# Tail of a recommendation tower: z3's sum in column halves, parts of the MLP's first layer moved, the last x2 copied by rows

## The diff under test

`sum_z3` writes its 12 matmuls alternately to rows 0 to 63 and rows 64 to 127 of the bank, six each, so z3 becomes two partial sums; the MLP's first layer adds them by having z3's weights twice, one copy on each row half. z2 has a tile of its own and its own matmuls; the first layer is now 12 matmuls, not 8: the z1 ones of m = 0, 1 stand ahead of the last transposes, those of m = 2, 3 between the last interactions and z3's sum, the z2 ones behind that sum, the z3 ones last. z2's copies follow the interactions' copies. The last x2 is copied by ACT (rows 0 to 63) and DVE (rows 64 to 127) in one instruction each, instead of by ACT in two halves of the samples; both transposes wait for both copies.

```diff
-        mlp1_banks = [spread_ps[:, 0, 0], spread_ps[:, 0, 1], x1_ps[:, 0], spread_ps[:, 1, 0]]
-        mlp2_banks = [spread_ps[:, 1, 1], x2_ps[:, 1]]
-        y_bank = x1_ps[:, 1]
+        mlp1_banks = [x1_ps[:, 0], x1_ps[:, 1], spread_ps[:, 0, 0], spread_ps[:, 0, 1]]
+        mlp2_banks = [spread_ps[:, 1, 0], spread_ps[:, 1, 1]]
+        y_bank = x2_ps[:, 1]
...
-            (top1_z23[:], top1[HIDDEN:3 * HIDDEN, :]),
+            (top1_z2[:], top1[HIDDEN:2 * HIDDEN, :]),
+            (top1_z3[0:HIDDEN, :], top1[2 * HIDDEN:3 * HIDDEN, :]),
+            (top1_z3[HIDDEN:P, :], top1[2 * HIDDEN:3 * HIDDEN, :]),
...
-            return z23[HIDDEN:P, columns], z3_banks[c][HIDDEN:P, 0:PAIR_B]
+            return z3_halves[:, columns], z3_banks[c][:, 0:PAIR_B]
+
+        def x2_rows(u):
+
+            rows = slice(u * HIDDEN, (u + 1) * HIDDEN)
+            return (x2[rows, 1].rearrange("p b d -> p d b"),
+                    x2_ps[rows, 1, :].rearrange("p (d b) -> p d b", d=DIM))
...
-                pe.wait_ge(x2_copied, 2 * c + half + 1)
+                if c:
+                    pe.wait_ge(x2_rows_copied[0], 1)
+                    pe.wait_ge(x2_rows_copied[1], 1)
+                else:
+                    pe.wait_ge(x2_copied, half + 1)
...
-                for k in range(HALF_F):
-                    mm = nc.tensor.matmul(z3_banks[c][HIDDEN:P, 0:PAIR_B], w2_sb[:, k, :],
-                                          inter[:, k, c * PAIR_B:(c + 1) * PAIR_B],
-                                          start=(k == 0), stop=(k == HALF_F - 1))
+                for k in range(HALF_F // 2):
+                    for half in range(2):
+                        of = half * HALF_F // 2 + k
+                        mm = nc.tensor.matmul(z3_banks[c][half * HIDDEN:(half + 1) * HIDDEN, 0:PAIR_B], w2_sb[:, of, :],
+                                              inter[:, of, c * PAIR_B:(c + 1) * PAIR_B],
+                                              start=(k == 0), stop=(k == HALF_F // 2 - 1))
                 mm.then_inc(z3_made, 1)
+
+            def mlp1_z1(m):
+                nc.tensor.matmul(mlp1_banks[m][:, 0:SAMPLES], top1_z1_dense[:, m * P:(m + 1) * P], z1_dense[:],
+                                 start=True, stop=False)
...
+            pe.wait_ge(z1_reduced, PAIRS * D_STEPS)
+            pe.wait_ge(z3_copied[0], 1)
+            mlp1_z1(0)
+            mlp1_z1(1)
             transpose_groups(1, 0)
             transpose_groups(1, 1)
             pe.wait_ge(block_ready, 3)
             interact(2, range(CHUNK_G))
             interact(3, range(CHUNK_G // 2))
             interact(4, range(CHUNK_G // 2, CHUNK_G))
-            pe.wait_ge(z3_copied[0], 1)
+            mlp1_z1(2)
+            mlp1_z1(3)
             sum_z3(1)
-
-            pe.wait_ge(z1_reduced, PAIRS * D_STEPS)
+            pe.wait_ge(z2_copied, len(INTERACTIONS) - 1)
+            pe.wait_ge(z2_copied_by_dve, 1)
             for m in range(M1):
-                nc.tensor.matmul(mlp1_banks[m][:, 0:SAMPLES], top1_z1_dense[:, m * P:(m + 1) * P], z1_dense[:],
-                                 start=True, stop=False)
+                nc.tensor.matmul(mlp1_banks[m][:, 0:SAMPLES], top1_z2[:, m * P:(m + 1) * P], z2[:],
+                                 start=False, stop=False)
             pe.wait_ge(z3_copied[1], 1)
             for m in range(M1):
-                nc.tensor.matmul(mlp1_banks[m][:, 0:SAMPLES], top1_z23[:, m * P:(m + 1) * P], z23[:],
+                nc.tensor.matmul(mlp1_banks[m][:, 0:SAMPLES], top1_z3[:, m * P:(m + 1) * P], z3_halves[:],
                                  start=False, stop=True).then_inc(mlp1_made, 1)
...
-                z2_to, z2, inter_to, others = inter_places(n)
-                nc.vector.tensor_copy(z2_to, z2)
+                z2_to, of_z2, inter_to, others = inter_places(n)
                 nc.vector.tensor_copy(inter_to, others).then_inc(inter_copied[n], 1)
+                nc.vector.tensor_copy(z2_to, of_z2).then_inc(z2_copied_by_dve, 1)
...
+            dve.wait_ge(products_used, len(DVE_PAIRS))
+            dve.wait_ge(pool_products_used, len(POOL_PAIRS) * PAIRS)
+            to, of = x2_rows(1)
+            nc.vector.tensor_copy(to, of).then_inc(x2_rows_copied[1], 1)
...
+            def copy_last_x2():
+
+                act.wait_ge(products_used, len(DVE_PAIRS))
+                act.wait_ge(pool_products_used, len(POOL_PAIRS) * PAIRS)
+                to, of = x2_rows(0)
+                copy(to, of).then_inc(x2_rows_copied[0], 1)
...
-            copy_x2(0)
+            copy_x2()
             copy_groups(0, 0)
             copy_groups(0, 1)
             copy_inter(0)
+            copy_z2(0)
             copy_inter(1)
+            copy_z2(1)
             copy_z3(0)
-            copy_x2(1)
+            copy_last_x2()
             copy_groups(1, 1)
             copy_inter(2)
             copy_inter(4)
+            copy_z2(2)
+            copy_z2(4)
             copy_z3(1)
             act.wait_ge(top_loaded, 16 * len(TOP_LOADS))
             for m in range(0, M1, 2):

```

More of the change, by code:

```diff
@@ L118, in dlrm_cin_tower @@
         inter = sb("inter", [P, HALF_F, SAMPLES])
-        z23 = sb("z23", [P, SAMPLES])
+        z2 = sb("z2", [HIDDEN, SAMPLES])
+        z3_halves = sb("z3_halves", [P, SAMPLES])
         z1_dense = sb("z1_dense", [HIDDEN + N_DENSE, SAMPLES])
@@ L125, in dlrm_cin_tower @@
         top1_z1_dense = sb("top1_z1_dense", [HIDDEN + N_DENSE, TOP1])
-        top1_z23 = sb("top1_z23", [P, TOP1])
+        top1_z2 = sb("top1_z2", [HIDDEN, TOP1])
+        top1_z3 = sb("top1_z3", [P, TOP1])
         top2_sb = sb("top2_sb", [P, M1, TOP2])
@@ L187, in dlrm_cin_tower @@
         pool_products_made, pool_products_used = sem("pool_products_made"), sem("pool_products_used")
-        x2_copied = sem("x2_copied")
+        x2_copied, x2_rows_copied = sem("x2_copied"), [sem("x2_rows_copied_0"), sem("x2_rows_copied_1")]
         groups_made, groups_copied = sem("groups_made"), [sem("groups_copied_0"), sem("groups_copied_1")]
         inter_made, inter_copied = sem("inter_made"), [sem(f"inter_copied_{n}") for n in range(len(INTERACTIONS))]
+        z2_copied, z2_copied_by_dve = sem("z2_copied"), sem("z2_copied_by_dve")
         z3_made, z3_copied = sem("z3_made"), [sem("z3_copied_0"), sem("z3_copied_1")]
@@ L224, in inter_places @@
             blocks = bank[:, 0:(end - first) * BLOCK].rearrange("p (n t b) -> p t n b", n=end - first, b=GROUP)
-            return (z23[0:HIDDEN, b].rearrange("p (n b) -> p n b", b=GROUP), blocks[0:HIDDEN, 0],
+            return (z2[:, b].rearrange("p (n b) -> p n b", b=GROUP), blocks[0:HIDDEN, 0],
                     inter[:, :, b].rearrange("p t (n b) -> p t n b", b=GROUP), blocks[:, 1:])
@@ L686, in copy_x1, with copy_x2 @@
                     copy(x1_twice[rows, c, u], x1_ps[u * HIDDEN:(u + 1) * HIDDEN, c]).then_inc(x1_twice_ready[c][u], 1)
-            def copy_x2(c):
-                act.wait_ge(products_used, len([n for n in DVE_PAIRS if n[0] <= c]))
-                act.wait_ge(pool_products_used, len(POOL_PAIRS) * (c + 1))
+            def copy_x2():
+                act.wait_ge(products_used, len([n for n in DVE_PAIRS if n[0] == 0]))
+                act.wait_ge(pool_products_used, len(POOL_PAIRS))
                 for half in range(2):
                     b = slice(half * CHUNK_B // 2, (half + 1) * CHUNK_B // 2)
-                    copy(x2[:, c, b].rearrange("p b d -> p d b"),
-                         x2_ps[:, c, :].rearrange("p (d b) -> p d b", d=DIM)[:, :, b]).then_inc(x2_copied, 1)
+                    copy(x2[:, 0, b].rearrange("p b d -> p d b"),
+                         x2_ps[:, 0, :].rearrange("p (d b) -> p d b", d=DIM)[:, :, b]).then_inc(x2_copied, 1)
+            def copy_last_x2():
[3 more added lines that the diff above has]
+                copy(to, of).then_inc(x2_rows_copied[0], 1)
             def copy_groups(c, half):
@@ L704, in copy_inter, with copy_z2 @@
                 act.wait_ge(inter_made, n + 1)
-                z2_to, z2, inter_to, others = inter_places(n)
-                copy(z2_to, z2)
+                _, _, inter_to, others = inter_places(n)
                 copy(inter_to, others).then_inc(inter_copied[n], 1)
+            def copy_z2(n):
+                z2_to, of_z2, _, _ = inter_places(n)
+                copy(z2_to, of_z2).then_inc(z2_copied, 1)
             def copy_z3(c):
```

## What the kernel has to compute

```python
def _cin_forward(X0, Ws):
    F_ = X0.shape[1]
    Xk = X0
    outs = []
    for W in Ws:
        H_prev = Xk.shape[1]
        Wr = W.reshape(F_, H_prev, W.shape[1])
        Xk = jnp.einsum('bfd,bhd,fho->bod', X0, Xk, Wr)
        outs.append(Xk.sum(axis=2))
    return jnp.concatenate(outs, axis=1)
...
h = jnp.concatenate([z, dense_ctx], axis=1)
h = jnp.maximum(h @ W_top1 + b_top1, 0.0)
h = jnp.maximum(h @ W_top2 + b_top2, 0.0)
y = h @ W_top3
```

## Where the time went without the edit

| | before |
|---|---|
| time, median of 3 runs | 99.94 us (99.84 to 99.98) |
| time of the profiled execution | 100.71 us |
| span of its slowest core | 98.8 us |
| spans of its eight cores | 97.0 to 98.8 us |
| granted TensorE clock, every core | 1.000 |
| PE busy | 65.9 us, 67% |
| DVE busy | 46.4 us, 47% |
| ACT busy | 27.1 us, 27% |
| POOL busy | 44.7 us, 45% |

### One profiled run, no edit

The page is one execution under the profiler, slowest core; times in us unless marked ns, Lnnn a source line. Parts: engine busy times, 40 slices in busy tenths (PEclk is TensorE's granted clock), DMA queues, the critical chain, the costliest instruction groups (busy, mean ns, idle before and its releaser), DMA issues.

```text
span 98.8 us, 1079 instructions; the slowest of 8 cores (97.0 to 98.8 us)
## 1 busy us (share of the span) xinstructions
PE 65.9 (67%) x398; PEld 27.1 (27%) x399; DVE 46.4 (47%) x75; ACT 27.1 (27%) x55; POOL 44.7 (45%) x43
## 2 busy tenths in 40 slices
PE   0000000000059999999998899999999999967992
PEld 0000000000023347323212121222235244636980
DVE  0005523551414143384669886649877279011030
ACT  5000010010101013584595748400420101053131
POOL 0477777777777800380000029999999000000000
PEclk9999999999999999999999999999999999999999
DMA  1799991000000003500000000000000000000000
GB/s 19 84 272 213 238 265 26 7 7 7 7 7 7 7 3 95 64 0 0 10 0 0 0 0 0 0 0 0 0 0 7 0 0 0 0 3 0 7 0 0
DMA packets 5703, 3.34 MB, mean 34 GB/s; under 512 B 3425, under 2 KB 5234, under 8 KB 5698
## 3 DMA queue, kind: packets, MB, share of 16 engines
q1 hardware_dynamic: 4928, 3.08, 14.3%
q0 software_dynamic: 768, 0.20, 2.0%
q10 hardware_dynamic: 2, 0.00, 0.0%
HBM read 3.08 MB, written 0.20 MB: 33 GB/s over the span
## 4 chain that ended last, share of the span: by engine, by line
PE 52%; issue 18%; DVE 13%; DMA 9%; POOL 3%; ACT 3%; DVEq 0%
PE x_ps L411 20%; DMA embedded<-in_tbl,ids_sb 6%; PE x_ps L366 5%; PE spread_ps L376 4%; POOL embedded L268 3%; PE spread_ps L357 3%; PE x_ps L445 3%; DVE embedded_parts L586 3%; DVE products L609 3%; PE x_ps L347 3%; DVE embedded_parts L584 3%; DMA ids_sb<-in_ids 3%; PE spread_ps L335 2%; DVE embedded_parts L580 2%; DVE embedded_rest L582 2%
## 5 line engine op out<-in xcount | busy, mean ns | idle before, releaser
L325 PE MATMUL x_ps<-select_tile,ident_bf 128*128 128x512 bf16 x34 | 10.7, 476 | 28.4 <-DMA embedded<-in_tbl,ids_sb 28.3
L268 POOL DMA_INDIRECT embedded<-in_tbl,ids_sb x24 | 23.8, 991 | 10.3 <-issue 7.0
L609 DVE TENSOR_TENSOR products<-spread_ps,x_twice 128x1024 f32<-128x1024 f32 x20 | 23.6, 1220 | 8.1 <-PE spread_ps L376 8.0
L411 PE MATMUL x_ps<-products,w_sb 128*64 128x512 f32 x80 | 20.2, 608 | 0.6 <-DVE products L609 0.6
L291 POOL TENSOR_TENSOR pool_products<-pool_spread,x_twice 128x1024 f32<-128x1024 f32 x4 | 9.4, 2358 | 14.6 <-ACT pool_spread L663 14.6
L325 PEld LDWEIGHTS x_ps<-select_tile,ident_bf 128*128 128x128 bf16 x35 | 4.0, 117 | 34.0 <-issue 31.9
L580 DVE CAST embedded_parts<-embedded 128x64 bf16<-128x64 f32 x6 | 2.0, 338 | 16.2 <-DMA embedded<-in_tbl,ids_sb 16.2
L600 DVE TENSOR_TENSOR squares<-squares,spread_ps 112x1024 f32<-112x1024 f32 (+2 forms) x6 | 7.3, 1220 | 4.5 <-PE spread_ps L357 3.1
L663 ACT ACTIVATE embedded_df<-embedded 128x64 f32<-128x64 f32 x6 | 2.2, 360 | 23.7 <-DMA embedded<-in_tbl,ids_sb 23.7
L281 POOL TENSOR_TENSOR block_x<-grouped_x,mask 128x1536 f32<-128x1536 f32 x2 | 5.7, 2834 | 6.4 <-DMA grouped_x<-x_groups 6.4
L663 ACT ACTIVATE squares<-x_ps 112x512 f32<-112x512 f32 (+2 forms) x12 | 6.5, 592 | 4.0 <-PE x_ps L347 4.0
(11 more groups left out here) (73 smaller groups left out, 71.2 us busy)
## 6 DMA issues: line engine op xcount, KB each, us to landing
top_sb<-in_top SPq DMA_DIRECT2D x1, 512.0 KB
w_sb<-in_w SPq DMA_DIRECT2D x5, 96.0 KB
select_f_sb<-in_select_f SPq DMA_DIRECT2D x1, 448.0 KB
embedded<-in_tbl,ids_sb POOLq DMA_INDIRECT x24
w_sb<-in_w SPq DMA_DIRECT2D x1, 384.0 KB
top_z<-in_top SPq DMA_DIRECT2D x1, 256.0 KB
select_g_sb<-in_select_g SPq DMA_DIRECT2D x1, 192.0 KB
x_groups<-embedded_df SPq DMA_DIRECT2D x1, 192.0 KB
```

Source lines behind the costliest of these rows:

```text
L268: nc.gpsimd.indirect_dma_start(out=embedded[:, f, :], out_offset=None, in_=tables[f], in_offset=bass.IndirectOffsetOnAxis(ap=ids_sb[:, f:f ...
L325: nc.tensor.matmul(x1_ps[:, 0], ident_bf16[:, 0], select_tile[:].rearrange("p f h -> p (f h)")[:, 0:BANK], start=True, stop=True)
L411: mm = nc.tensor.matmul(x2_ps[u * HIDDEN:(u + 1) * HIDDEN, c, :], w1_sb[:, t % 2, t // 2, :], of_q[:, a, :], start=(q == order[0] and a == ...
L609: nc.vector.tensor_tensor(products[:, n % RING], slot_of(c, q, u), x1_twice[:, c, u].unsqueeze(1).broadcast_to([P, 2, BANK]), ALU.mult).th ...
```

## Forecast, written ahead of the run

The prediction took the dependent chain in the last 12 us, with TensorE's clock granted in full, as the bound. Its terms, -0.78 - 0.09 + 0.42 = -0.45 us, gave 99.5 us, between 98.95 and 99.9.

## Timing with the edit

New time over old: 0.9924, so faster.

| | before | after |
|---|---|---|
| time, median of 6 runs | 99.96 us (99.84 to 100.4) | 99.26 us (99.1 to 99.57) |
| ratio to before | | 0.9924 (0.9899 to 0.9949) |
| time of the profiled execution | 100.71 us | 99.10 us |
| span of its slowest core | 98.8 us | 97.3 us |
| granted TensorE clock, every core | 1.000 | 1.000 |

A forecast was written before the change was run, and what follows sets the result against it.

The forecast's parts named there:

- The change acts in the last 12 us.: Last 12 us, where every step waits for the one before: what the change takes from that chain comes off the time.
- z3's last sum falls by 0.78 us, as its halves run side by side as layer 2's do.: z3's sum in the last 12 us: 1.58 us becomes 0.8 us in two column halves, a gain of 0.78 us.
- z1's pairs cost nothing where they go, z2's matmuls take z1's place, together 0.: First layer: z1 matmuls leave for idle time, as many z2 matmuls take their place behind the sum; both 0.
- the 0.53 us that the forecast gave it: Gap from the start of the last z2 copy to z3's sum, which the other z1 pair just fits.
- z2's later copies give 0.09 us.: With z2 copied after the interactions, the last interaction copy starts 0.09 us earlier.
- The row copies cost 0.42 us, since a copy of 64 rows with 512 elements each is no shorter.: Last x2 copies: ACT again takes about 1.03 us, transposes and the chain behind start later; cost 0.42 us.
- The forecast's other case, copies of 0.6 us: Both row copies of x2 take only 0.6 us, and the time is 99.1 us; no chance given.

## Looking back

### Why the time is 99.26 us, and where the forecast was right and wrong

The forecast was 99.5 us, a gain of 0.45 us, and the measured gain is 0.70 us. But the reckoning placed all of it in the tail, which runs from the last x2 copy to the copy of y, and there the gain is 0.01 us. The main cause of the measured gain is z3's first sum, for c = 0, which stands between layer-2 matmuls ahead of the tail: split into two column halves it takes 0.70 us instead of 1.40, in a stretch in which TensorE has no gap. With this sum alone put back into one half the kernel took 100.04 us, and the stretch from the layer-2 matmuls ahead of the sum to the x2 copy took 5.03 us instead of 4.33. The last sum gains as much, but in the tail the rest of the change uses that up.

That the time fell within the forecast range is luck: a gain of 0.69 us was left out, and the tail was taken for 0.44 us better than it is. With the tail alone the time would have stayed that of the kernel before.

The whole account, from the stretches of the kernels with one part changed: first sum -0.69, last sum -0.69, row copies +0.49, the step between z2 and z3 +0.20, together -0.69 us; measured -0.70 us.

- **"The change acts in the last 12 us."** This step failed. The edit is in the function that both sums call, and the first sum, which the forecast left out without a reason, is not hidden work: VectorE's last products were ready at 83.99 us in the kernel before, and the sum ran until 85.07 us, so TensorE, not VectorE, set the pace. That was readable in the trace of the kernel before. It was worth 0.69 us.
- **z3's last sum falls by 0.78 us, as its halves run side by side as layer 2's do.** Right in mechanism and a little too large: 1.58 to 0.85 us in the traces, and with the last sum alone put back into one half (1.54 us) the kernel took 99.96 us and the tail 0.69 us more. The Trainium skill's page "TensorEngine Tiling (Array Packing)", section "Key Properties", says that tiles of the array carry out weight loads and matmuls in parallel; the trace agrees, at 1.8 times the rate for two tiles (1.54 us against 0.85).
- **z1's pairs cost nothing where they go, z2's matmuls take z1's place, together 0.** The first half held for the two pairs together: with all four z1 matmuls back behind the sum the tail grew by 1.15 us, and the sum started no earlier (4.43 us after the x2 copy, against 4.44). It held by two small effects that cancel, as the second pair takes 0.64 us and does not fit the 0.53 us that the forecast gave it. The kernel with z1 behind the sum took 100.99 us, of which 0.6 us is not in its trace and stays open. The second half was 0.20 us short. z2's matmuls contract over 64 rows and z3's over 128, and the first z3 matmuls behind such a change took 0.64 us a pair and not 0.45. With z2 widened to 128 rows by zeros the step was gone and the kernel took 99.01 us. The same section of the Trainium skill's page says that a change of the tiling mode drains TensorE. The step agrees with that; the runs show only that it comes with the change of rows.
- **z2's later copies give 0.09 us.** They gave nothing: the copy of the last interactions did start sooner (0.05 us after the interactions, before 0.11), but z1's second pair holds TensorE for 0.64 us in that gap, and the sum follows it and not the copy. The rows that the forecast went by give 0.08 us (90.19 to 90.27).
- **The row copies cost 0.42 us, since a copy of 64 rows with 512 elements each is no shorter.** Right in mechanism, and 0.07 us short: both took 1.02 us, and with the last x2 copied by ACT in two sample halves again the kernel took 98.81 us and the tail was 0.49 us shorter. The forecast's other case, copies of 0.6 us, didn't occur. The extra 0.07 us is mostly the start of the transposes, 0.15 us behind the copies' end where it had been 0.05 us.

Within 0.01 us, these misses make up the 0.44 us by which the tail was taken for too good: 0.20 us for the step, 0.09 us for z2's copies, 0.07 us for the row copies and 0.09 us for the sum (0.78 against 0.69). So two parts of the change pay and two cost. With the sample-halves copy the kernel was measured at 98.81 us; that copy together with z2 of 128 rows was not tried.

### What to carry to other kernels

When a diff edits a helper, list all of its call sites and ask of each what sets the pace there; a call between other matmuls on a busy TensorE is worth as much as one in the tail. A copy split by rows over two engines is as long as one engine's copy of all elements, so split it by the elements within a row and let the first consumer start on the first part; here one engine alone did that and won 0.49 us, while two engines with such a split were not tried. Splitting a contraction into pieces of different row counts has a price at each change, and zeros that bring them to one size can be cheaper.

### What the runs showed of the hardware

- A change from matmuls that contract over 64 rows to matmuls over 128 rows cost 0.19 to 0.20 us: the first pair took 0.64 us and not 0.45. From 80 rows to 128 it cost nothing (0.45 us in the kernel before, 93.39 us), and from 80 to 64 the first pair took 0.64 us again (with z1 behind the sum, 91.79 us). The same 0.64 us appears between z3's sum, whose results have 64 rows, and the z1 or z2 matmuls behind it, whose results have 128, in every kernel here; that one wasn't taken apart.
- A reordering copy of 64 rows by 512 elements from PSUM took 1.02 us on VectorE and 1.02 us on ScalarE at the same time, on one bank; ScalarE alone took 1.03 us for two copies of 128 rows by 256 elements. ScalarE's straight copies of 64, 96, 112 and 128 rows by 512 elements all took 0.59 us, so the number of rows doesn't count.
- TensorE started its transposes 0.15 us after the row copies' end with a z1 pair ahead of them, and 0.25 us after without it (86.37 to 86.62 us with z1 behind the sum). After the first sample-half copy it was 0.05 us, with the pair ahead and without it. Why isn't known.
